# The last pass' bias: laid into the row buffer by GpSimd and added to by the loads, in place of a third correction matmul

## The edit

The third product of each correction and the diagonal matrices are gone. GpSimd writes bias times deviation into the row buffer, in four pieces per row, and issues the load of each piece itself, as a load that adds to what is there. The loads leave SyncE, which keeps the stores; the loads of rows 0 and 1 are issued ahead of the weights of block 15. The last of the seven corrections, where the attention term has 256 columns only, is split in two. The ring of the stores has 16 places in place of 8, and the waits for a place of y go by a table.

```diff
+    def issue_add(self, eng, out, in_):
+        self.s[self.i % self.r].inc(eng.dma_start(out, in_, accum_op=ALU.add), 16)
+        self.i += 1
...
+        place_of = [0, 4, 2, 6, *[4 * t - 8 for t in range(4, T)]]
...
-        s_n2 = mk("s_n2"); s_y = mk("s_y"); r_y = Ring(nc, st, "s_yd", 8)
+        s_n2 = mk("s_n2"); s_y = mk("s_y"); r_y = Ring(nc, st, "s_yd", 16)
...   # GpSimd, after load_w(14)
+                def bias_row(t):
+                    if t >= 2:
+                        g.wait_ge(s_n2.h, t - 1)
+                    for q in range(4):
+                        cols = slice(q * 1024, q * 1024 + (1024 if q < 3 else 512))
+                        zu = m[f"zu{t % 2}"][:, cols]
+                        if t >= 2:
+                            if q < 3:
+                                g.wait_ge(s_y.h, 3 * (t - 2) + q + 1)
+                            else:
+                                g.wait_ge(s_yv.h, t - 1)
+                        s_pb.inc(g.tensor_scalar(out=zu, in0=m["brow"][:, cols],
+                                                 scalar1=m["std"][:, t:t + 1], scalar2=None,
+                                                 op0=ALU.mult))
+                        g.wait_ge(s_pb.h, 4 * t + q + 1)
+                        r_zu[q].issue_add(g, zu, z_d[t * 128:t * 128 + 128, cols])
+
+                g.wait_ge(s_b8.h, 16)
+                g.wait_ge(s_std.h, 2)
+                g.wait_ge(s_hte.h, T)
+                for t in range(2):
+                    z_stored(g, UIDX[(13, t)])
+                    bias_row(t)
                 load_w(15)
+                for k in range(NEV - NZB, NEV):
+                    z_stored(g, k)
+                for t in range(2, T):
+                    bias_row(t)
...   # SyncE
-                def load_z(t, q):
-                    ...
-                        store_y(t, q)
-                        if t + 2 < T:
-                            load_z(t + 2, q)
+                        store_y(t, q)
...   # TensorE, corr(i)
-                        te.wait_ge(s_b8.h, 16)
-                    if pr == 0:
-                        te.wait_ge(s_dg.h, t + 1)
...
-                    te.matmul(cbank(i), hwT[:, tok], m["btb"][:, at_:at_ + 512],
+                    te.matmul(cbank(i)[:, 0:n], hwT[:, tok], m["btb"][:, at_:at_ + n],
                               start=True, stop=False)
+                    ins = te.matmul(cbank(i)[:, 0:n], oT[:, tok], WRt[:, at_:at_ + n],
+                                    start=False, stop=True)
...
-                    ins = te.matmul(cbank(i), m[f"dg{t % 4}"], m["brow"][:, at_:at_ + 512],
-                                    start=False, stop=True)
+                        ins = te.matmul(cbank(i)[:, n:512], hwT[:, tok],
+                                        m["btb"][:, at_ + n:at_ + 512], start=True, stop=True)
...   # ScalarE
-                def deviations(t):
-                    ...
-                            r_y.landed(sc, 4 * (t - 2 if t >= 2 else t))
+                            r_y.landed(sc, place_of[t])
...   # VectorE, last_quarter(t)
-                    r_y.landed(v, 4 * (t - 2 if t >= 2 else t) + 1)
+                    r_y.landed(v, place_of[t] + 1)
```

More of the change, by code:

```diff
@@ L218, in build_program @@
         place(regR, ("zu0", D, BF16), ("zu1", D, BF16), ("brow", D, BF16), ("jk", 2048, BF16),
-              *[(f"dg{i}", 128, BF16) for i in range(4)], ("su0", 9, F32), ("su1", 9, F32), ("sq20", 2, F32), ("sq21", 2, F32),
+              ("su0", 9, F32), ("su1", 9, F32), ("sq20", 2, F32), ("sq21", 2, F32),
               ("fcols", 10, F32))
@@ L271, in build_program @@
         s_hw = mk("s_hw"); s_ht = mk("s_ht"); s_hte = mk("s_hte"); s_up = mk("s_up")
-        s_c = mk("s_c"); s_cu = mk("s_cu"); s_dg = mk("s_dg"); s_sq2 = mk("s_sq2")
+        s_c = mk("s_c"); s_cu = mk("s_cu"); s_pb = mk("s_pb"); s_sq2 = mk("s_sq2")
         r_zu = [Ring(nc, st, f"s_zu{q}", 2) for q in range(4)]
@@ L465, in store_y @@
                     r_y.issue(sy, y_d[t * 128:t * 128 + 128, q * 1024:q * 1024 + 1024], yp[t][q])
-                k2 = UIDX[(13, LAGR)]
-                for k in range(RT * T, k2):
+                for k in range(RT * T, NEV):
                     store_z(k)
[L471 to L479, removed]
                 for t in range(T):
@@ L482, in _ @@
                         store_y(t, q)
-                        if t + 2 < T:
-                            load_z(t + 2, q)
-                for i in range(4 * T - 8, 4 * T):
+                for i in range(4 * T - 16, 4 * T):
                     r_y.landed(sy, i)
@@ L806, in square_z @@
                         accum_out=m[f"sq2{t % 2}"][:, half:half + 1]))
[L808 to L812, removed]
                 for t in range(T):
-                    if t + 3 < T:
-                        deviations(t + 3)
                     square_z(t, 0)
```

## The program it belongs to

```python
# x: (2, 8192, 4096); attention within each token, over 32 heads, with one shared k and v
q = einsum('bsD,Ddh->bsdh', x, Wq) + bq
k, v = einsum(x, Wk) + bk, einsum(x, Wv) + bv
o = einsum('bsde,bse->bsd', softmax(q k / sqrt(128)), v)
x = layernorm(x + broadcast(o over the 32 heads))
# feed-forward: one 4096x4096 product with bias, and 8 gated low-rank experts
w = router probabilities laid onto the experts
lora = einsum('bter,eor->bto', (x A) * w, B) * 2
x = layernorm(x + x @ base_W.T + base_b + lora)
```

## Baseline

| | |
|---|---|
| Time, median of 3 runs | 1363.48 us (1357.58 to 1449.21) |
| Profiled execution | 1368.05 us, span of its slowest core 1366.5 us |
| Busy share of the span | TensorE 89%, VectorE 57%, ScalarE 40%, GpSimd 12% |
| DMA in the span | 187.86 MB, mean 137 GB/s |
| The last pass (first direct product of block 14 done, to the end) | from 1152.5 us to 1366.5 us of the span |
| GpSimd, fill of 128x1024 bf16 (its widest operation here) | 984 ns |

### Profiler output for the unedited kernel

The page is one execution under the profiler, slowest core; times in us unless marked ns, Lnnn a source line. Parts: engine busy times, 40 slices in busy tenths (PEclk is TensorE's granted clock), DMA queues, the critical chain, the costliest instruction groups (busy, mean ns, idle before and its releaser), DMA issues.

```text
span 1366.5 us, 29162 instructions; the slowest of 8 cores (1353.1 to 1366.5 us)
## 1 busy us (share of the span) xinstructions
PE 1216.6 (89%) x10752; PEld 961.4 (70%) x10768; DVE 780.8 (57%) x1502; ACT 548.2 (40%) x856; POOL 161.1 (12%) x323
## 2 busy tenths in 40 slices
PE   2199799999999779999799697999999999699995
PEld 1088588888888757677566475676788798467774
DVE  2240045677845944348858578587788751255554
ACT  0011011111111026578577485787711111467776
POOL 4000011101111212301112011111110000000000
PEclk9999999999999979999989899899999999889998
DMA  9899999999999999936644656445447035468787
GB/s 119 78 161 163 171 175 170 147 167 160 172 167 170 167 151 141 146 65 93 108 83 70 117 93 114 71 79 104 80 87 130 8 68 137 138 203 264 260 250 254
DMA packets 96860, 187.86 MB, mean 137 GB/s; under 512 B 15824, under 2 KB 46800, under 8 KB 94416
## 3 DMA queue, kind: packets, MB, share of 16 engines
q0 software_dynamic: 44160, 122.82, 58.7%
q1 hardware_dynamic: 52560, 63.17, 15.7%
HBM read 260.52 MB, written 48.24 MB: 226 GB/s over the span
## 4 chain that ended last, share of the span: by engine, by line
PE 47%; DMA 18%; DVE 14%; another core or an unknown queue 8%; issue 8%; ACT 2%; POOL 1%; DVEq 0%; ACTq 0%; POOLq 0%; SPq 0%
PE pF L509 29%; DMA wqs<-wq 12%; DVE wqk L881 4%; PE pS L565 4%; DMA xw<-xr 4%; DVE wr L845 3%; PE pS L591 3%; PE pN L612 2%; DVE xT L1032 2%; PE pN L574 2%; DMA w<-wt 2%; PE pS L650 1%; PE pS L550 1%; PE pS L548 1%
## 5 line engine op out<-in xcount | busy, mean ns | idle before, releaser
L509 PE MATMUL pF<-w,xT 128*128 128x256 bf16 x8192 | 945.6, 276 | 68.5 <-DMA w<-wt 59.1
L509 PEld LDWEIGHTS pF<-w,xT 128*128 128x128 bf16 x8192 | 798.6, 99 | 203.3 <-issue 102.5
L729 ACT ACTIVATE p<-pS 128x1024 bf16<-128x1024 f32 x256 | 248.0, 1021 | 83.5 <-PE pS L591 83.5
L698 ACT ACTIVATE zo<-pF 128x256 bf16<-128x256 f32 x224 | 86.2, 385 | 454.7 <-PE pF L509 454.7
L881 DVE TENSOR_REDUCE wqk<-wqs 128x64 bf16<-128x2048 bf16 x64 | 144.0, 2279 | 178.2 <-DMA wqs<-wq 178.2
L845 DVE TENSOR_REDUCE wr<-w 128x64 bf16<-128x2048 bf16 x52 | 189.6, 3656 | 20.2 <-DMA w<-wt 19.7
L997 DVE SCALAR_TENSOR_TENSOR xr<-xr,ob 128x1024 bf16<-128x1024 bf16 x64 | 76.4, 1223 | 11.0 <-DMA xr<-xr 10.5
L591 PE MATMUL pS<-qx,kx 32*128 32x512 bf16 x512 | 53.4, 391 | 31.2 <-ACT p L729 31.2
L804 ACT ACTIVATE jk<-zu 128x2048 bf16<-128x2048 bf16 x32 | 61.1, 1910 | 42.2 <-DVE zu L1112 28.2
L565 PE MATMUL pS<-wqk,xT 128*128 128x257 bf16 x512 | 60.5, 281 | 16.3 <-DVE wqk L881 16.3
L311 POOL DMA_DIRECT2D w<-wt x64 | 34.1, 546 | 306.5 <-PE pF L509 187.3
(11 more groups left out here) (121 smaller groups left out, 735.2 us busy)
## 6 DMA issues: line engine op xcount, KB each, us to landing
w<-wt POOLq DMA_DIRECT2D x64, 512.0 KB, 13.8
wqs<-wq POOLq DMA_DIRECT2D x64, 512.0 KB, 11.4
y<-y SPq DMA_DIRECT2D x64, 512.0 KB, 6.3
xT<-xt POOLq DMA_DIRECT2D x16, 1024.0 KB, 104.6
xr<-xr POOLq DMA_DIRECT2D x64, 256.0 KB, 5.6
z<-zo SPq DMA_DIRECT2D x224, 64.0 KB, 7.4
zu<-z SPq DMA_DIRECT2D x48, 256.0 KB, 6.2
xs<-xr POOLq DMA_DIRECT2D x40, 256.0 KB, 5.8
```

Source lines behind the costliest of these rows:

```text
L509: ins = te.matmul(pF[k % 2][:, 0:HW], xT[:, t, c, :], W[h % 2][:, c, :], start=(i == 0), stop=(close and i == NCH - 1))
L698: s_ge.inc(sc.activation(m[f"zo{k % n}"], pF[k % 2][:, 0:HW], AF.Copy))
L729: s_ex.inc(sc.activation(m[f"p{Q % 2 * 2 + half}"], pS[half], AF.Exp, scale=SCALE_Q))
```

## On the chip

The edit cost 5.2% of the run time.

The changed kernel takes 1432.26 us (median of 4 runs, 1429.76 to 1434.0) against 1363.08 us: a ratio of 1.052, 95% interval 1.0481 to 1.056. It is slower by 5.2%, about 69 us.

The account below looks back on a forecast made before the run. Transfers and the two-buffer loop were to eat TensorE's gain (a row of 10.1 us): a row at 12.2 us, 0.6 us more over some 14 rows, adds 8 us to the kernel before, giving 1372 us, range 1338 to 1412.

Parts of the forecast that it names:

- about 1 us by the fill in the table: Last pass, row buffer loop: each GpSimd multiply was priced at about 1 us, taken from a fill.
- the loop through the two buffers: Last pass: GpSimd multiply, issue and 6.2 us landing must fit before the buffer's next correction; it just closes if landings stay short.
- The gain that was right: Last pass: seven fewer products save TensorE 1.5 us a row, to 10.1 us, 24 us over sixteen rows, if TensorE stays the limit.
- first reason for a loss: Last pass, transfers: stores and adding loads cost a row 6.8 + 6.0 = 12.8 us, above 11.63.
- the price of adding: Last pass: adding loads priced like the software queue's at 153 GB/s, 6.0 us for a row's 0.92 MB.
- that of the stores: Last pass: a row's 2.10 MB of stores at 307 GB/s with full DMA engines, 6.8 us.
- way to slower: Last pass: adding costs four times a plain load, a row 18.8 us, kernel about 1,455 us; slower by over 2%: 0.32.
- the longer landings that the forecast feared: Last pass: a fuller DMA makes it unlikely that loads keep landing in 6.2 us, so the buffer loop may not close.

## Review

### Why the prediction was wrong

The forecast was 1372 us, 1338 to 1412, most likely no difference over 2%; the kernel took 1432 us.

**The main cause.** GpSimd's queue became the pace of the last pass: four multiplies and four issues in series take 16.15 us a row, all but back to back, where TensorE's row had taken 11.63 us. With the multiply left out of rows 2 to 15 and the adding loads kept, the row fell to 11.53 us and the ratio to the kernel before from 1.052 to 1.0042.

**The step that failed** is the price of that multiply, "about 1 us by the fill in the table". A fill of 128x1024 bf16 reads no tensor; it took 984 ns. The multiply of the same shape takes 2849 ns beside plain loads (3148 ns in the record beside adding ones, which overlaps the issue ahead of it by 0.25 us). From 2849 ns for 1,024 elements a partition and 1570 ns for 512, with plain loads, it is 2.5 ns an element and 0.3 us besides. The term was too small by a factor of three.

**A step that was missing.** GpSimd was counted only as latency in the loop through the two buffers, never as an engine with a row to finish. A row's four multiplies alone, 3 x 2.85 + 1.57 = 10.1 us, are as long as TensorE's shortened row; the 0.5 us until each multiply's end is seen and the 0.9 us to issue each adding load come on top. At the forecast's 1 us the same series would be at most 4 x (1 + 0.5 + 0.9) = 9.6 us (an estimate from these gaps), just under TensorE's 10.1: so it is the wrong price that made GpSimd the limit, and a sum per row and engine would have shown how little room that price had.

The Trainium skill, page "GPSIMD Engine Reference", section "4.1 Engine selection", calls one-input elementwise work on GpSimd roughly line-rate, and two-input work about half of VectorE's speed. The measurement here differs: this operation with one tensor input took 2849 ns for 1,024 elements a partition, 3.5 times the 810 ns of VectorE's multiply-and-add of 128x1024 bf16 into f32 in the same pass of the kernel before.

**The gain that was right.** Seven products fewer were to save 1.5 us a row, down to 10.1. With neither multiply nor adding rows followed each other at 10.11 us where no load was late. Of the 24 us over sixteen rows that run brought some 16 us (ratio 0.9885), since other rows waited for loads (one took 12.62 us).

**The transfers were not what held it.** The forecast's first reason for a loss was that adding loads fill the DMA engines: 153 GB/s for them and 307 GB/s for the stores, 12.8 us a row. But the engines were less busy after the change than before (0.76 against 0.85). Only with the multiply left out of rows 2 to 15 did the transfers come to the fore. Then the software queue moved the adding loads at 158 GB/s (8.97 MB in 47.2% of 120 us) and the other queue the stores at 367 GB/s (20.67 MB in 46.9%). By these rates a row of 0.92 and 2.10 MB takes 5.8 + 5.7 = 11.5 us (an estimate), and 11.53 us was measured: the price of adding was about right, that of the stores too high. With plain loads and no multiply the software queue moved 10.30 MB in 35.4%, 242 GB/s. Adding cost 1.5 times a plain load there, not the four times that the forecast named as its way to slower. That way was part of its chance of 0.32 for slower; it came slower for another reason.

**The loop through the two buffers** was the second reason: multiply, issue and landing might not fit before the buffer's next correction. In the changed kernel only the first multiply of row 2 waited for a buffer, at the start of the pass (25.4 us); later none did, and a load landed after 5.5 us (6.2 before). With the multiply left out of rows 2 to 15 a load took 10.4 us to land, the longer landings that the forecast feared, but the row was still no longer than before.

**What was left out.** The loads of rows 0 and 1 stand ahead of block 15's weights in GpSimd's order, with eight multiplies between. The weights were issued at 1157.54 us, and TensorE waited 6.24 us for the first of them. The first results came 34.9 us after TensorE had closed block 14's first unit, where it had been 23.2 us. Without multiply and adding in these two rows alone they came after 20.2 us, and the ratio was 1.0426: about 13 us of the 69.

**The sum.** From a ratio of 1.000, taking the product away with nothing in its place gives 0.9885; GpSimd's multiplies with plain loads bring 1.040; adding on top brings 1.052. The multiply is worth 0.05, the adding 0.012. That last part comes from GpSimd too: the issue of an adding load held it 894 ns instead of 588, and the row was 16.19 us instead of 14.65.

### What to carry to other kernels

Work that moves to an idle engine is a new candidate for the limit: add up its row (operations, gaps to its own waits, issues) and set it beside the row of the engine that is relieved. Price an operation by a row of its own kind: here an operation that reads a tensor took three times a fill of the same width. An engine that computes and issues loads in its program order delays the loads behind its work, here the weights by 11.2 us, so look at what stands after the new work in its queue.

### What was not expected of the hardware

- A multiply by a per-partition column on GpSimd took 2.85 us for 128x1024 bf16 and 1.57 us for 128x512, three times a fill of the same width (0.98 us).
- Its end and the issue of a load that waits for it lay 0.52 us apart at the least, both on GpSimd.
- An adding load held GpSimd 894 ns at its issue (mean in the changed kernel), a plain one 539 to 588 ns (means of two runs).
- Adding loads moved 158 GB/s of software queue time where plain ones moved 242 GB/s, with the DMA engines 95% and 92% busy over the same 120 us.
